# A two-pass adjacency kernel: e is centered through W and x, h is squared where it lies turned, and w gets a third buffer

## The diff under test

W_u and W_i are turned and centered on the chip, and e takes 2x centered, halved, instead of x; so e, and with it h, has a mean of zero in each row. h is squared as it lies, one instruction for a block; a product with a two-column matrix of 1/64 sums the squares into variances (ez holds the squares in between). Centered gamma is made by one scaling with a column instead of a turn and a product. The inverse roots of h are made for block 0 and then for blocks 1 to 4 together, apart from those of w, which has three buffers instead of two; its squares no longer go to the third.

In last_adds the second argument is the add, of eight, after which PE turns to block 0 of h (then norm_group, before turn_group).

```diff
@@ input transform, PE: xc now ahead of xw, W centered in between
+                if b < 2:
+                    pe.wait_ge((in_Wu, in_Wi)[b], 16 * 2)
+                    turned(bank_of(2 + b)[:, 0:P], W2[:, b, :]).then_inc(Wt_done, 1)
+                pe.wait_ge(xT_ready[0], b + 1)
                 ...
                     last = mm(turn[b % 2][:, q * P:(q + 1) * P], xT[b % 2][:, q, :], center[:, :], start=True, stop=True)
                 last.then_inc(xc_done, 1)
+                if b < 2:
+                    pe.wait_ge(Wt_out, b + 1)
+                    mm(bank_of(NB - 1)[:, b * P:(b + 1) * P], Wt[:, b, :], center[:, :], start=True,
+                       stop=True).then_inc(Wc_done, 1)
+                pe.wait_ge(Wc_out, 1 if users else 2)
+                for q in range(KB // 2):
+                    last = mm(bank_of(b)[:, q * P:(q + 1) * P], xT[b % 2][:, q, :], W2[:, 0 if users else 1, :],
+                              start=True, stop=True)
+                last.then_inc(xw_done[0], 1)
@@ ScalarE, the same stretch
+            for i in range(2):
+                if i == 0:
+                    turned_out(0, 0, bank_of(0))
+                act.wait_ge(Wt_done, i + 1)
+                nc.scalar.activation(Wt[:, i, :], bank_of(2 + i)[:, 0:P], copy).then_inc(Wt_out, 1)
+                act.wait_ge(Wc_done, i + 1)
+                nc.scalar.activation(W2[:, i, :], bank_of(NB - 1)[:, i * P:(i + 1) * P], copy).then_inc(Wc_out, 1)
                 ...
@@ e, VectorE
-                dve.wait_ge(in_x[b], 16)
-                V.tensor_tensor(group(ez, b), hg[b % 2][:, :, :], group(xa, b), ALU.add).then_inc(v_ready[0], 1)
+                dve.wait_ge(xc_out, b + 1)
+                V.scalar_tensor_tensor(group(ez, b), group(xb, b), 0.5, hg[b % 2][:, :, :], ALU.mult,
+                                       ALU.add).then_inc(v_ready[0], 1)
@@ gamma: turned_g, turned_gamma and centered_g with their two copies and two products are gone
-                    V.tensor_tensor(centerg[:, :].rearrange("p (n f) -> p n f", n=2),
-                                    center[:, :].rearrange("p (n f) -> p n f", n=2),
-                                    over_n(rows[:, 0, :], 2), ALU.mult).then_inc(centerg_ready, 1)
+                    V.tensor_scalar(centerg[:, :], center[:, :], gamma_col, None, ALU.mult).then_inc(centerg_ready, 1)
@@ PE, between the passes
-                last_adds(0, 4)
+                last_adds(0, 5)
+            def variance_of_h(b):
+                pe.wait_ge(sq_ready[0], b + 1)
+                for q in range(4):
+                    at_ = max(b - 1, 0) * KB + 2 * q
+                    last = mm(hvar[min(b, 1)][:, at_:at_ + 2], ez_flat[:, b * BANK + q * P:b * BANK + (q + 1) * P], over_halves[:, :],
+                              start=True, stop=True, skip_group_check=True)
+                last.then_inc(hvar_done, 1)
-            turn_group(0, 1)
+            product_with_gamma(1)
+            for b in range(1, NB):
+                variance_of_h(b)
+            for b in range(2, NB):
+                product_with_gamma(b)
             for b in range(NB):
-                if b + 2 < NB:
-                    turn_group(0, b + 2)
                 turn_x(1, b, b, xb, norm_bank(b))
@@ ScalarE, between the passes
             def squares_of_h(b):
-                for k in range(KB):
-                    last = nc.scalar.activation(ez[:, b * KB + k, :], src[:, k // 4, k % 4, :], ACT.Square,
-                                                accum_out=sm[:, 1, b * KB + k:b * KB + k + 1])
+                nc.scalar.activation(ez_flat[:, b * BANK:(b + 1) * BANK], hT[:, b * BANK:(b + 1) * BANK],
+                                     ACT.Square).then_inc(sq_ready[0], 1)
+            root(0, 0, KB)
+            squares_of_w(0)
+            main_out(0, (0, 2))
+            for b in range(1, NB):
+                squares_of_h(b)
+            ...
+            root(1, KB, K - KB)
+            for b in range(NB):
+                root(2 + b, b * KB, KB)
+                if b + 1 < NB:
+                    squares_of_w(b + 1)
+                turned_out(1, b, norm_bank(b))
@@ VectorE, between the passes
+            inverse_of_h(0, 0, KB)
+            scaled_product(0)
+            with_residual(0)
+            main_out(0, (0, 2))
+            degrees_floor()
+            inverse_of_h(1, KB, K - KB)
+            for b in range(NB):
+                if b + 1 < NB:
+                    scaled_product(b + 1)
+                sum_of_squares(b)
+                if b + 1 < NB:
+                    with_residual(b + 1)
+                inverse_root(2 + b, b * KB, KB, u_done, b + 1)
+                if b == 0:
+                    inverse_degrees()
+                if b:
+                    make_z(b - 1)
+                if b == NB - 1:
+                    dve.wait_ge(x_ready[1], b)
+                    V.tensor_tensor(group(xb, b), wb[b % 3], over_f(sm[:, 5, b * KB:(b + 1) * KB], KB),
+                                    ALU.mult).then_inc(x_ready[1], 1)
+            make_z(NB - 1)
```

More of the change, by code:

```diff
@@ L97, in resnorm_kernel @@
         junk = work[:, 2 * KB:3 * KB, :]
+        wb = [hg[0], hg[1], junk]
+        ez_flat = ez[:, :, :].rearrange("p k f -> p (k f)")
         cy, cc = junk[:, 0:JP, :], junk[:, JP:2 * JP, :]
@@ L125, in resnorm_kernel @@
         bias3 = rows[:, 3, 0:1]
+        gamma_col = rows[:, 0, 0:1]
         halves = sb("halves", [P, F])
+        over_halves = sb("over_halves", [P, 2])
         par = sb("par", [P, 4])
@@ L187, in resnorm_kernel @@
         xc_out = sem("xc_out")
-        turned_g = sem("turned_g")
-        turned_g_out = sem("turned_g_out")
-        centered_g = sem("centered_g")
         u_done = sem("u_done")
+        Wt_done = sem("Wt_done")
+        Wt_out = sem("Wt_out")
+        Wc_done = sem("Wc_done")
+        Wc_out = sem("Wc_out")
+        over_ready = sem("over_ready")
+        hvar_done = sem("hvar_done")
+        hu_ready = sem("hu_ready")
+        w_half = sem("w_half")
         sum2_done = sem("sum2_done")
@@ L222, in resnorm_kernel @@
         passed = {nc.sync: sem("passed_sp"), nc.tensor: sem("passed_pe"), nc.vector: sem("passed_dve")}
-        NVARS0, NVARS1 = NB + 1, NB
+        NVARS0, NVARS1 = NB + 2, NB
         cnt = [hacc[:, 4 * BANK:5 * BANK], hacc[:, 3 * BANK:4 * BANK], tacc[:, 0:CW[2]]]
@@ L245, in bank_of @@
             return hacc[:, b * BANK:(b + 1) * BANK]
-        turned_gamma = junk[:, 4:6, :].rearrange("p a f -> p (a f)")
+        Wt = junk[:, 0:4, :].rearrange("p (i a) f -> p i (a f)", i=2)
+        hvar = [turn[0][:, 0:KB], turn[1][:, 0:K - KB]]
         def norm_bank(b):
@@ L407, in _ @@
             pool.tensor_tensor(halves[:, :], center[:, 0:F], center[:, F:P], ALU.add).then_inc(halves_ready, 1)
+            pool.memset(over_halves[:, :], 1.0 / F).then_inc(over_ready, 1)
+            pool.wait_ge(over_ready, 1)
+            pool.memset(over_halves[0:F, 1:2], 0.0).then_inc(over_ready, 1)
+            pool.wait_ge(over_ready, 2)
+            pool.memset(over_halves[F:P, 0:1], 0.0).then_inc(over_ready, 1)
+            pool.wait_ge(over_ready, 3)
             bc, mean = rows[:, 1, :], sm[:, 5, 0:1]
-            pool.wait_ge(in_beta, 16 * 2)
+            pool.wait_ge(in_beta, 16 * 3)
             pool.wait_ge(beta_mean, 1)
@@ L425, in _ @@
             for b in range(NB - 1):
-                w, u = hg[b % 2][:, :, :], sm[:, 5, b * KB:(b + 1) * KB]
-                pool.wait_ge(u_done, b + 2)
+                w, u = wb[b % 3], sm[:, 5, b * KB:(b + 1) * KB]
+                pool.wait_ge(u_done, b + 1)
                 pool.tensor_tensor(xb[:, b * KB:(b + 1) * KB, :], w,
@@ L611, in last_adds @@
                     if c == turn_at:
-                        turn_group(s, 0)
+                        turn_group(s, 0) if s else norm_group(0)
                 last.then_inc(bank_done[s], 1)
@@ L620, in first_pass @@
                     first_group(0, 0, grp, True)
-                pe.wait_ge(centerg_ready, 1)
-                turned(bank_of(0)[:, 0:P], centerg[:, :]).then_inc(turned_g, 1)
                 pe.wait_ge(xc_out, NB)
                 back_turned(0, 0)
-                pe.wait_ge(turned_g_out, 1)
-                mm(bank_of(1)[:, 0:P], center[:, :], turned_gamma, start=True, stop=True).then_inc(centered_g, 1)
                 later_panels(0)
-                last_adds(0, 4)
+                pe.wait_ge(centerg_ready, 1)
+                pe.wait_ge(over_ready, 3)
+                last_adds(0, 5)
             def add_degrees():
@@ L650, in second_pass, with product_with_gamma, norm_group @@
                 turn_group(1, 1)
+            def variance_of_h(b):
[5 more added lines that the diff above has]
+                last.then_inc(hvar_done, 1)
+            def product_with_gamma(b):
+                pe.wait_ge(hT_ready[0], 1 if b == 0 else 3)
+                if b:
+                    pe.wait_ge(hT_ready_v[0], 2)
+                for q in range(4):
```

(108 more changed lines are left out.)

8 lines of the change are left out of this document (removed).

## The computation

```python
def _L0(e0, adj, W_u, diag_u, par_u, W_i, diag_i, par_i, gamma, beta):
    u = par_u[0] * par_u[1] * (diag_u[:, None] * e0[:2048] @ W_u) + e0[:2048]
    i = par_i[0] * par_i[1] * (diag_i[:, None] * e0[2048:] @ W_i) + e0[2048:]
    e = concatenate([u, i])
    h = adj @ (adj.T @ e)
    return (h - mean(h)) * rsqrt(var(h) + eps) * gamma + beta + e0
x = layernorm(x + _L0(x, adj, ...))            # the layernorm of w below
x = layernorm(x + _L1(x, adj, W, b))           # z = dinv * (x @ W); relu(dinv * (adj.T @ z + z) + b)
...
```

## Baseline

| what | value |
|---|---|
| median of 3 runs | 1108.93 us |
| the profiled execution's own time | 1111.18 us |
| its span in the trace | 1109.5 us |
| PE busy, share of the span | 1060.6 us, 96% |
| VectorE (DVE) busy | 884.8 us, 80% |
| ScalarE (ACT) busy | 653.1 us, 59% |
| GpSimd (POOL) busy | 60.4 us, 5% |

### Its profile

One profiled execution on the slowest core, in us unless ns is written; L12 is line 12 of the kernel. 1 busy time (PEld: TensorE's weight loads), 2 busy tenths in 40 slices (PEclk: granted clock), 3 DMA queues, 4 the chain that ended last, 5 costly groups with the idle time before them and its releaser, 6 DMA issues.

```text
span 1109.5 us, 42005 instructions
## 1 busy us (share of the span) xinstructions
PE 1060.6 (96%) x16560; PEld 685.2 (62%) x16560; DVE 884.8 (80%) x1494; ACT 653.1 (59%) x1614; POOL 60.4 (5%) x138
## 2 busy tenths in 40 slices
PE   7889999999999978999999999999899999999996
PEld 6565666666666656666666666666555565655654
DVE  4989999999999975477887878787777667667675
ACT  2776778787878743323232332323267778778785
POOL 2000000000000001101010110101011000000000
PEclk9999999999999999999999999999999999999998
DMA  9999999999999606788989898998470495444301
GB/s 273 351 335 318 358 361 361 363 362 362 363 361 366 232 26 192 251 284 258 313 272 309 275 309 281 286 290 277 95 144 1 95 222 114 95 95 95 71 0 24
DMA packets 266954, 261.84 MB, mean 236 GB/s; under 512 B 26220, under 2 KB 266900, under 8 KB 266900
## 3 DMA queue, kind: packets, MB, share of 16 engines
q1 hardware_dynamic: 265936, 260.97, 77.4%
q10 hardware_dynamic: 964, 0.15, 0.1%
HBM read 232.25 MB, written 27.53 MB: 234 GB/s over the span
## 4 chain that ended last, share of the span: by engine, by line
PE 90%; ACT 4%; DVE 3%; issue 2%; ACTq 0%; POOL 0%; DVEq 0%; POOLq 0%
PE ps L498 31%; PE ps L540 25%; PE ps L720 8%; PE ps L751 7%; PE ps L753 7%; PE ps L553 7%; PE ps L491 1%; ACT at L983 1%; PE ps L524 1%; ACT work L839 1%; PE ps L477 1%; PE ps L727 1%; PE ps L664 1%; PE ps L689 0%; ACT ez L794 0%
## 5 line engine op out<-in xcount | busy, mean ns | idle before, releaser
L1079 DVE STREAM_TRANSPOSE at<-nat 128x1024 f32<-128x1024 f32 x380 | 436.8, 1209 | 44.8 <-PE ps L553 42.2
L498 PE MATMUL ps<-nat,ez 128*64 128x256 f32 x3200 | 357.9, 382 | 3.6 <-issue 2.9
L540 PE MATMUL ps<-at,xT 32*64 32x512 f32 x3840 | 336.4, 596 | 1.3 <-issue 1.3
L540 PE MATMUL ps<-at,tv 32*64 32x512 f32 x1280 | 325.0, 596 | 0.0
L498 PEld LDWEIGHTS ps<-nat,ez 128*64 128x64 f32 x3200 | 230.2, 137 | 117.8 <-issue 10.0
L983 ACT ACTIVATE at<-ps 128x512 int16<-128x512 f32 (+1 forms) x480 | 218.1, 528 | 64.5 <-PE ps L753 64.2
L1390 DVE CAST wr<-at 128x512 fp32r<-128x512 bf16 (+1 forms) x480 | 171.0, 387 | 82.3 <-ACT at L983 60.5
L839 ACT ACTIVATE work<-at 128x1280 bf16<-128x1280 f32 x154 | 193.3, 1256 | 0.5
L828 ACT ACTIVATE xT<-tv 32x128 f32<-32x128 f32 x480 | 147.5, 307 | 38.6 <-DVE tv L1242 31.4
L553 PEld LDWEIGHTS ps<-at,xT 32*64 32x64 f32 x3840 | 122.4, 131 | 58.8 <-issue 55.9
L540 PEld LDWEIGHTS ps<-at,xT 32*64 32x64 f32 x3840 | 117.6, 131 | 40.3 <-issue 40.0
(11 more groups left out here) (145 smaller groups left out, 651.8 us busy)
## 6 DMA issues: line engine op xcount, KB each, us to landing
nat<-in_adj SPq DMA_DIRECT2D x390, 512.0 KB, 7.1
mask_t<-hT SPq DMA_DIRECT2D x80, 320.0 KB, 6.9
nat<-mask_t SPq DMA_DIRECT2D x64, 320.0 KB, 6.9
at<-mask_t SPq DMA_DIRECT2D x16, 320.0 KB, 10.2
xa<-in_x SPq DMA_DIRECT2D x5, 256.0 KB, 4.8
ez<-xb SPq DMA_DIRECT2D x16, 80.0 KB, 2.2
out_x<-xa SPq DMA_DIRECT2D x16, 80.0 KB, 2.0
W<-in_L_gnn_W_u ACTq DMA_DIRECT2D x2, 16.0 KB, 3.8
```

The costliest lines, as they stand in the source:

```text
L498: return mm(tacc[h * F:(h + 1) * F, 0:PW], ez[:, k, :], nat[:, k, :], start=opens, stop=(k >= K - 2), skip_group_check=True)
L540: last = mm(hacc[h * F:(h + 1) * F, q * BANK:(q + 1) * BANK], x_of_quadrant(par_, q, x, j), cols[:, h, :, :], start=(first and c == 0), st ...
L1079: V.transpose(quad[par_][:, :, GK * grp:GK * (grp + 1), :].rearrange("p c k a -> p k c a"), nat[:, GK * grp:GK * (grp + 1), :].rearrange(" ...
```

## Forecast, written ahead of the run

VectorE was taken to pace the first pass, and a chain over PE, ScalarE and VectorE the middle: 1108.9 + 1.1 (front) - 2.4 (middle) = 1107.6 us, range 1104.8 to 1110.3 us.

## On the chip

Change in run time: +0.55%.

The changed kernel took 1114.93 us (median of 8, 1111.17 to 1116.86) against 1108.55 us for the kernel before; the ratio is 1.0055, with a 95% interval of 1.0041 to 1.0070. On another chip, further down, it was 1.0047 (1.0031 to 1.0063). So the loss is 5 to 6 us, outside the forecast range, and to the side that was given one chance in ten.

The account below looks back on a forecast made before the run.

Parts of the forecast that it names:

- the side that was given one chance in ten: Whole kernel: slower by over 0.2%, chance 0.10; faster by over 0.2% had 0.38, within 0.2% had 0.52.
- the sum for the stage between the passes: End of first pass to the copy at 438.05: 4.8 us gained, 2.0 and 0.4 us lost, giving -2.4 us.
- the late start: Front: the input transform waits for W and for centering products, partly hidden; +1.1 us carried into the first pass.
- the first pass has no slack: First pass: VectorE sets the pace at 18.0 us a panel and cannot absorb a late start.
- the chain in which W is turned, centered and copied twice: Front, before the first product with W: a stall of 0.6 us with its product, one copy taking 0.28 us.
- a loss in lead: Between the passes, before block 1 may be scaled: four variance products must run, 3.6 to 6 us; net loss 2.0 us.
- a gain on three blocks: Between the passes: VectorE work per block falls from 5.6 to about 4.0 us, some 1.6 us each, 4.8 us.
- a loss on the last: Between the passes, last block: its own output now stands behind z of the block before, 0.4 us lost.
- an earlier start: Between the passes: with fewer products it stands against the variance products' 3.6 to 6 us, leaving a 2.0 us loss.
- The way to the other side: Variance products wholly at the slow level with exposed weight loads, middle gains nothing, front costs 1.1 to 2.5 us: 1111.4 us.

Follow-up runs that it names:

- second trace: The changed kernel run again as it is, on another chip, against the kernel before: 1115.11 us, ratio 1.0047 (1.0031 to 1.0063).

## Review

### Why the prediction was wrong

The measured outcome, 0.5% slower, has two causes of about the same size, which add up as far as the intervals can tell. With only the new input transform the kernel took a ratio of 1.0020 of before (1.0007 to 1.0033, 2.2 us), with only the new stage between the passes 1.0024 (1.0007 to 1.0042, 2.7 us), with both 1.0047 (1.0031 to 1.0063, 5.2 us) on one chip and 1.0055 on another. Two steps of the forecast failed: the sum for the stage between the passes, -2.4 us, where every trace of it shows a loss, and the size of the late start, 1.1 us.

- **That the first pass has no slack, and hands a late start on in full: right from the fifth of its 20 panels on, not ahead of it.** From there the panels stood 18.03 us apart in every trace. In the first pair of traces the copy of the first panel's sums was 2.59 us late and the end of the pass 2.56 us late; in a second trace of the changed kernel 4.05 us became 3.33, and with W left uncentered 0.93 us late became 0.38 us early. What moves in the first four panels was not found.
- **The late start at the front, put at 1.1 us: right in kind, mis-sized.** With the new front the copy of the first panel's sums came 1.6 to 4.05 us late in five traces (2.6 us in the changed kernel's first); with the front alone the ratio gives 2.2 us. Three things were left out or priced low. The forecast gave 0.6 us to the chain in which W is turned, centered and copied twice; for the first block alone it held the product with W up by 1.0 us (2.86 us after the centering product, and 1.87 with W left uncentered). How much it adds by the first copy is less sure: 1.66 us against the first trace, 0.7 to 3.1 us against the five. ScalarE issues one more load (gamma in two halves) ahead of its table load, which began at 7.92 us instead of 7.22. And at that point PE is still slow, in both kernels: eight products took 2.07 us where they later take 1.06, so that work added there costs more; in the slower trace the second block's products still took 1.91 us. In both traces the granted clock column reads 1.00 there, so the level is taken from the durations. The Trainium skill, "TensorE: Matmul & The Clock Gate" (section "Part 1: The HAM clock gate"), says that how many matmuls run cold at a kernel's start differs from run to run; by that page, the traces agree: 1.05 and 1.91 us for the same eight products of one program.
- **The stage between the passes, forecast at -2.4 us: wrong, and the step that failed is the sum.** The forecast added a loss in lead (from the end of the pass to the scaling of the second block), a gain on three blocks (from there to the scaling of the fifth), and a loss on the last (from there to the first copy of the second pass). These are the same three stretches, in us against the kernel before:

| stretch | forecast | first trace | second trace | new stage alone | one variance product a block | PE kept busy |
|---|---|---|---|---|---|---|
| lead | +2.0 | +1.85 | +2.79 | +3.60 | -2.31 | -0.30 |
| three blocks | -4.8 | -4.43 | -2.85 | -4.43 | -2.95 | -2.22 |
| last block | +0.4 | +2.83 | +2.84 | +2.83 | +2.85 | +2.85 |
| stage | -2.4 | +0.25 | +2.78 | +2.00 | -2.41 | +0.33 |

- **The term that missed in every trace is the last block: 0.4 us forecast, 2.8 us measured.** Scaling now runs a block ahead of the rest, so its spacing counts as a gain what is paid behind the last scaling. Seen by z, the output of a block in this stage, the fifth came 3.3 us after the fourth before and 4.1 us after the change; by the order of the code, the last blocks of before had nothing of h left to do.
- **The loss in lead, put at 2.0 us: right in one trace, low by 0.8 to 1.6 us in the others.** It is the wait of VectorE for the variances of blocks 1 to 4, which one batch of sixteen small products on PE gives. They took 5.8 us in the first trace, mostly at the slow level, and 6.7 to 6.8 us in three others, wholly or nearly so at it, since PE had idled 2.5 us ahead of them waiting for h to be copied out; VectorE waited 6.7 to 8.5 us. The forecast put them at 3.6 to 6 us, though the slow products that it read, eight in 2.04 us, make up to 8 us of the 32 instructions, and then let "an earlier start" take most of that away. With one such product for each block in place of four, VectorE waited 2.6 us, the stage was 34.63 us against 37.29, and the ratio 1.0024 (1.0009 to 1.0040) against 1.0047 (1.0031 to 1.0063), on different chips.
- **The way to the other side that the forecast named** (products wholly at the slow level, no gain in the middle, up to 2.5 us from the front) is near to what came true, and it was beyond the range at 1111.4 us. It was still too low, as it gave the middle zero where a loss was possible, and 2.5 us to the front where up to 4.05 us was measured.

So the main cause is a start of the first pass that comes later than was priced (2.2 us of the total), and a batch of sixteen small products put on the one path that VectorE waits on, at a place where PE has just gone slow (2.7 us for the new stage as a whole). Keeping PE busy ahead of them cut them from 6.7 to 3.6 us, yet the kernel did not get faster (1.0053, 1.0035 to 1.0071, against 1.0047): the stage, at 37.37 us, was 2.45 us below that of the second trace but no shorter than that of the first, and in the one trace slow stretches turned up later. What of the stage's loss could be had back by the clock stays open.

A median is also needed to see it. In one profile of each, front and stage cost 2.8 us and the second pass gave 1.4 us back, mostly because in the profile of before PE fell to the slow level just there (granted clock 0.66 from 440 to 445 us, 1.00 after the change). Two traces alone would have called this change 1.4 us.

### What to carry to other kernels

An fp32 matmul with a moving side of two columns is no small one when its stationary side is 128x128: here sixteen of them cost as much as sixteen full ones, and in one batch they are a wait for whoever needs the first result. Where a stage is a chain over several engines, follow the output of each block to the end, and not the spacing of one instruction that the change has moved to another place in the order. Work ahead of a pass that one engine fills counts one for one only from where that engine is in fact full, here the fifth panel, and at this kernel's start it was paid at PE's slow level.

### What the runs showed of the hardware

- The two-column product is bound by its weights. At the fast level 32 instructions with 128x128 weights and 2 columns took 3.63 us, 113 ns each, with weight loads under way for all of it (3.65 us), and 24 with 128 columns 2.92 us, 122 ns each; at the slow level 6.83 us, 213 ns each, and 5.47 us, 228 ns each. The Trainium skill, "TensorE: Matmul & The Clock Gate" (section "LDWEIGHTS (loading the stationary operand)"), says that a load's time goes by the number of columns of the weights, which for 128 of them makes an estimate of 107 ns; by that rule, the traces agree that the moving side hardly matters here, and at the fast level they are near the estimate. At the slow level the measured 213 ns is twice that, and the measurement decides.
- After 2.5 us of idle time PE was at the slow level within a few us, although it was busy again: in the changed kernel's first trace the granted clock was 0.86 from 405 to 410 us and 0.50 from 410 to 415, in its second 0.83 and 0.50. With eleven products put into that gap it was 1.00 in both windows, and 0.63 and 0.50 in the two after.
- Executions of the changed kernel spread over 5.7 and 8.3 us on two chips, and those of before over 6.8 us on the second; the mean granted clocks of single executions went from 0.981 to 0.993, over all kernels here. Lower clocks mostly came with longer times, but not always: with PE kept busy the mean was 0.988 and the median 1116.27 us, beside 0.985 and 1115.11 us without.
